# Moving the two latent score tiles of local attention behind the sixth score tile

### Which function is being tuned?

```python
x = x + 0.5 * _L0_ffn_ref(_layernorm(x), ...)
x = x + _L0_attn_ref(_layernorm(x), ...)
...
# in _L0_attn_ref
sc = jnp.einsum('bhnid,bhnjd->bhnij', Qb, Kw) / np.sqrt(D)      # 16 heads, window of 64
p = jax.nn.softmax(jnp.where(mask, sc, -jnp.inf), axis=-1)
out = jnp.einsum('bhnij,bhnjd->bhnid', p, Vw)
...
lsc = jnp.einsum('bhsd,bhnd->bhsn', GQ, GK) / np.sqrt(LAT_HD)   # 8 latent heads, 64 latents
lp = jax.nn.softmax(jnp.where(lmask, lsc, -jnp.inf), axis=-1)
rem = jnp.einsum('bhsn,bhnd->bhsd', lp, GV)
...
out = gl * local + gr * rem
return out @ w_out
```

### What was edited?

The latent tiles and their splits follow score tile 5 in place of score tile 3, on TensorE and on VectorE; the turning of their maxima follows score tile 6 in place of 4; the waits on buffers are set to fit. SyncE issues the eight transfers of the latent queries behind all transfers of features, in place of between the halves.

```diff
@@ -675,6 +675,7 @@
         VC = HD + 1
         NJ, NL_JOBS = 8, 2
         NST = NJ + NL_JOBS
+        AFTER = 5
 
         sd = sb("sd", [P, NT])
         shift = sb("shift", [P, NT])
@@ -787,11 +788,11 @@
             for kind in ("q", "k"):
                 for m in range(KD):
                     place_features(kind, m, 0)
-            for c in range(2):
-                place_latent(c)
             for kind in ("q", "k"):
                 for m in range(KD):
                     place_features(kind, m, 1)
+            for c in range(2):
+                place_latent(c)
             sp.wait_ge(s["pj_a"], acts(LAST_V))
             sp.dma_start(Vp[0:WIN, 1:TPB, :, :], V[WIN:P, 0:TPB - 1, :, :]).then_inc(s["vp"], 16)
             sp.dma_start(Vp[WIN:P, :, :, :], V[0:WIN, :, :, :]).then_inc(s["vp"], 16)
@@ -1036,7 +1037,7 @@
             evacuate(GATE_JOB)
             for n in range(NJ):
                 top(n)
-                if n == 3:
+                if n == AFTER:
                     latent_top(0)
                     latent_top(1)
                     split_latent()
@@ -1143,13 +1144,13 @@
                     if n == 1:
                         pe.wait_ge(s["pj_a"], acts(LAST_V - 1))
                         pe.wait_ge(s["pj_d"], dves(GATE_JOB))
-                    if n == 4:
+                    if n == AFTER + 1:
                         pe.wait_ge(s["lmax"], 1 + a)
-                    if n == 5:
+                    if n == AFTER + 2:
                         pe.wait_ge(s["lmax"], 3 + a)
                         if a == 1:
                             pe.wait_ge(s["lTe"], 2)
-                    if n in (2, 3) or n >= 6:
+                    if 2 <= n <= AFTER:
                         pe.wait_ge(s["smax"], 2 * n - 3 + a)
                     for c in (2 * a, 2 * a + 1):
                         mm(bank[:, c, :], L.identb[:, :], band[:, g, :, :].rearrange("p t x -> p (t x)"),
@@ -1180,7 +1181,7 @@
                 bank = Z if g else R
                 for c in range(4):
                     if c % 2 == 0:
-                        pe.wait_ge(s["smax"], 2 * (2 + g) + 1 + c // 2)
+                        pe.wait_ge(s["smax"], 2 * (AFTER - 1 + g) + 1 + c // 2)
                     mm(bank[:, c, :], lkeyed[0:32, 0, 0:P], later[:, 4 * g:4 * g + 4, :, :].rearrange("p t e n -> p (t e n)"), start=True,
                        stop=False, skip_group_check=True)
                 for c in range(4):
```

### What did one profiled run look like?

The page is one execution under the profiler, slowest core; times in us unless marked ns, Lnnn a source line. Parts: engine busy times, 40 slices in busy tenths (PEclk is TensorE's granted clock), DMA queues, the critical chain, the costliest instruction groups (busy, mean ns, idle before and its releaser), DMA issues. The chain is left out here.

```text
span 458.2 us, 13543 instructions; the slowest of 8 cores (451.1 to 458.2 us)
## 1 busy us (share of the span) xinstructions
PE 392.2 (86%) x5585; PEld 239.9 (52%) x5585; DVE 314.3 (69%) x555; ACT 231.4 (51%) x369; POOL 144.1 (31%) x221
## 2 busy tenths in 40 slices
PE   1599698868999989987699999977799999998965
PEld 1266355434457736643367799754354454542442
DVE  3687774779566667887946758899578778860055
ACT  3688353202555248844132353444566766767722
POOL 3011586000000005051000498836846326542000
PEclk9999999967999989989989999998699999998999
DMA  6930059920400028200004346578983964212001
GB/s 198 232 125 1 1 68 141 136 27 1 93 4 4 0 53 248 93 5 9 5 8 152 120 115 131 136 205 227 171 233 78 214 160 119 80 71 47 1 1 47
DMA packets 53969, 43.10 MB, mean 94 GB/s; under 512 B 31772, under 2 KB 49836, under 8 KB 53716
## 3 DMA queue, kind: packets, MB, share of 16 engines
q1 hardware_dynamic: 51988, 35.50, 35.6%
q0 software_dynamic: 1920, 6.74, 4.1%
HBM read 23.73 MB, written 12.91 MB: 80 GB/s over the span
## 5 line engine op out<-in xcount | busy, mean ns | idle before, releaser
L2523 DVE TENSOR_REDUCE a1c_nm<-a1c_S 128x1 f32<-128x1024 f32 x58 | 68.8, 1219 | 8.2 <-PE a1c_S L2577 8.2
L2447 ACT ACTIVATE a1c_PT<-a1c_ST 128x896 f32<-128x896 f32 x51 | 46.6, 914 | 11.4 <-PE a1c_ST L2577 11.0
L2465 ACT ACTIVATE a1c_Pb<-a1c_S,a1c_nm 128x192 f32<-128x192 f32 (+1 forms) x58 | 24.0, 414 | 24.9 <-DVE a1c_nm L2523 24.9
L2391 POOL TENSOR_TENSOR a1c_lt<-a1c_lt 128x256 f32<-128x256 f32 (+5 forms) x56 | 31.7, 566 | 4.4
L386 DVE TENSOR_TENSOR f_hlo<-f_h,f_hhi 128x512 f16<-128x512 f32 x32 | 23.7, 742 | 12.5 <-ACT f_hhi L250 11.6
L1682 POOL TENSOR_TENSOR a1p_dev<-a1p_edged 128x256 f32<-128x256 f32 x2 | 1.6, 776 | 96.3 <-DMA a1p_BDu<-in_ends_dram 96.2
L422 PE MATMUL f_psH<-f_xhi,sw1T 128*128 128x512 f16 x64 | 25.8, 403 | 3.9 <-DVE f_xlo L299 3.9
L441 PE MATMUL f_psY<-sw2T,f_hhi 128*128 128x256 f16 x112 | 26.0, 273 | 3.3 <-DVE f_hlo L386 3.3
L244 ACT ACTIVATE f_h<-f_psH,b,a 128x512 f32<-128x512 f32 x32 | 24.7, 773 | 7.2 <-PE f_psH L422 6.0
L441 PE MATMUL f_psY<-sw2T,f_hlo 128*128 128x256 f16 x112 | 26.0, 272 | 0.0
L863 ACT ACTIVATE a_PT<-a_R 128x1024 f32<-128x1024 f32 x20 | 19.4, 1022 | 13.0 <-PE a_R L1228 11.8
(11 more groups left out here) (396 smaller groups left out, 1027.5 us busy)
## 6 DMA issues: line engine op xcount, KB each, us to landing
a_band<-a1c_Pb POOLq DMA_DIRECT2D x16, 384.0 KB, 3.7
a_bias<-a1b_G SPq DMA_DIRECT2D x16, 192.0 KB, 3.8
a1c_Dt<-a_band SPq DMA_DIRECT2D x16, 126.0 KB, 3.6
a1c_Q<-a_qk SPq DMA_DIRECT2D x24, 64.0 KB
a1c_KL<-a_qk SPq DMA_DIRECT2D x24, 64.0 KB
a1c_KR<-a_qk SPq DMA_DIRECT2D x24, 64.0 KB
a1c_Gx<-a_bias SPq DMA_DIRECT2D x16, 96.0 KB, 3.5
a1c_Gx<-a_bias SPq DMA_DIRECT2D x16, 80.0 KB, 4.1
```

The costliest lines, as they stand in the source:

```text
L2391: add = lambda o, x, y: nc.gpsimd.tensor_tensor(o, x, y, ALU.add)
L2447: nc.scalar.activation(PT[:, (q + PLACE) % 8, 0:SPAN], place(q)[:, 0:SPAN], ACT.Exp).then_inc(s["exp"], 1)
L2465: nc.scalar.activation(Pb[:, band_slot(t), w0:GW], own_scores(t)[:, I * P - 32 + w0:I * P - 32 + GW], ACT.Exp, bias=nm[:, n % 2, col:col + ...
L2523: nc.vector.tensor_reduce(nm[:, n % 2, col:col + 1], own_scores(t), AX.X, ALU.max, negate=True).then_inc(s["max"], 1)
```

### How fast was the old version?

| | before |
|---|---|
| median of 3 runs | 460.87 us (459.23 to 470.34) |
| profiled execution, its own time | 459.89 us |
| its span, slowest core (core 2) | 458.2 us |
| spans of the 8 cores | 451.1 to 458.2 us |
| PE / PEld busy | 392.2 us (86%) / 239.9 us (52%) |
| DVE / ACT busy | 314.3 us (69%) / 231.4 us (51%) |
| POOL busy | 144.1 us (31%) |
| mean granted TensorE clock, core 2 | 0.954 |

### Faster or slower?

| | before | after |
|---|---|---|
| median of 13 runs each | 459.23 us | 457.35 us |
| lowest run | 457.64 us | 455.91 us |
| profiled execution, its own time | 459.89 us | 456.01 us; its span 454.3 us |
| spans of the 8 cores | 451.1 to 458.2 us | 451.6 to 454.3 us |
| PE / DVE busy, slowest core (2) | 392.2 / 314.3 us | 388.2 / 314.7 us |

What follows compares the result with a forecast made beforehand. VectorE's row maxima pace the score stage, 2.35 us a tile, unless TensorE falls behind. From 96.56 us, tile 5, two latent tiles, reductions, splits and waiting reach 115.9, 4.3 us later; taken as 3: 463.5 us, range 457.5 to 466.0.

Steps and rivals of the forecast that it cites:

- the stand: TensorE stops 2.86 us inside the second latent tile's 16 matmuls, VectorE idles 2.73 us; read as late instruction fetch.
- the low clock behind it: After the stand TensorE works at 1.2 GHz until about 106 us; a score tile takes it 2.9 us.
- The size of a latent tile at the low clock: In the score stage, about 3.9 us each: 1.91 of preloads, and the 1.07 for 16 matmuls doubled.
- the side that I gave: The changed kernel slower, by 3 us taken from a sum of 4.3 us: 463.5 us.
- Bytes and backlog stay, so the fetch should end at the same 96.56 us: In the score stage, the late instruction fetch ends at 96.56 us as before, since neither moved transfer ends the stand.
- the 115.9 us that I gave for the end of the last reduction: End of VectorE's last score-stage reduction, summed from 96.56 us; 4.3 us later than 111.57 before.
- the wait for the second half of the features: Before score tile 4: second-half features land earlier; no wait for them was counted.
- The other side that I named: Fetch comes before its block is needed; stand, clock loss and 2.73 us idle go, some 3.5 us: about 457.4 us.
- the clock loss: TensorE's slowdown to 1.2 GHz after the stand, taken to vanish with it, within some 3.5 us in all.

### Why was the prediction wrong?

The kernel became 1.9 us faster (459.23 to 457.35 us, ratio 0.9957); I had forecast 463.5 us, with 457.5 as the lower bound. The reason I gave: TensorE stands in the kernel before for late instructions, the stand stays at its time, and the low clock behind it then falls on both latent tiles, which makes the score stage some 3 us longer.

**The main cause of the gain** is that SyncE stops issuing for about 3 us. In the kernel before, 1 MB of latent queries went out at once behind the first features; in the new order the next features are not computed yet, so nothing is issued from 70.7 to 73.7 us. The queue in front of the DMA engines is shorter from then on: a 128 KB copy of keys lands 6.6 us after its issue, where it took 11.8 (core 2). The 16 KB instruction transfers then pass the busy DMA engines at 77 to 79 and 86 to 89 us instead of 80 to 83 and 92 to 96, and TensorE no longer stands 2.6 to 3.4 us for instructions in the middle of a tile, as it did on seven of eight cores; a first stand of 1.0 to 2.0 us, one block of instructions earlier, is gone too. A kernel with this pause alone, the engines' order untouched, took 457.15 us (0.9952 of before). The changed kernel with the pause filled again, by half of the latent queries, took 460.75 us (1.0052), and its instruction transfers were late again.

**What was right.** The stand was read rightly as late instructions: it moves with those transfers, and it is gone wherever they are early. The Trainium skill, page "Runtime: NRT & Kernel Launch", section on instruction fetch mechanics, says that an engine's sequencer fetches blocks of 16 KiB, 256 instructions, over a DMA queue of its own; the trace agrees, with packets of 0.02 MB and 253 matmuls and weight loads between the two stands. The same section of the Trainium skill calls the cost of a block boundary mostly hidden; here it was 2.9 us on core 2, with the DMA engines busy all the time. The size of a latent tile at the low clock was right: I had estimated 3.9 us, and the second one took 3.7 (97.76 to 101.47 us, core 2). Whether the slowdown would have come had the transfers stayed late is not shown. With the latent tiles moved and SyncE's order left as it was, the kernel took 465.55 us, on the side that I gave, but for a wait of 3.7 to 7.4 us for features and not for my reason: no second stand appeared.

**The step that failed** is "Bytes and backlog stay, so the fetch should end at the same 96.56 us", that is, the late instruction transfer ends when it ended before. The bytes stayed, the backlog did not; the transfer passed at 86.6 us on core 2 in place of 93.3, and the stand was gone. I had looked at how much is moved and when it must land, not at when SyncE can issue each part. SyncE's waits for query jobs grew from one of 4.1 us in all to two of 7.1: issue times depend on what is computed, and the second half of the features is computed late. From that one step the rest followed: the 115.9 us that I gave for the end of the last reduction assumed a stand that was gone. It ended at 111.0 us.

Two smaller slips stand beside it. I put the wait for the second half of the features at nothing, as they land earlier; but score tile 4 also comes earlier (89.7 us in place of 97.1 on core 2), and it waited for them on six of eight cores. And 3 us more than the 460.87 us that I started from is 463.9, not 463.5.

**The other side that I named** was this case: the stand goes, with its idle time and its clock loss, 3.5 us in all, and the kernel takes 457.4 us. That the time came out at 457.35 us is luck: the 3.5 us were taken from 460.87, a median of three runs, and 13 runs gave 459.23. The gain was 1.9 us. I had taken the clock loss to go with the stand. It did not: TensorE stands 1.1 to 2.3 us at the start of score tile 4, on most cores for the features, and waits for VectorE's reductions, and the mean clock from 82 to 112 us is 0.77 to 0.94 after, where it was 0.83 on seven of eight cores before. At the lower clock the latent tiles are late for VectorE (0.58, 1.28 and 1.53 us of idle time on core 2). The score stage fell from 29.3 to 27.5 us (medians of the cores), and not to the 24.6 of the one core of the kernel before that had no stand and ran at a mean clock of 0.99. The lower bound of the range, 457.5 us, lay beside this very case and not below it.

**The two halves of the change.** Neither pays alone: with the latent tiles moved on TensorE and VectorE alone the ratio was 1.0112, with SyncE's order of transfers changed alone 1.0055. Together they are 0.9957. As the traces read, the later latent tiles find their queries landed (TensorE waited 4.5 to 5.9 us for them where only the transfers were moved), and the earlier features serve score tile 4. But a kernel with neither, only the pause, does as well, and better on the middle core (451.9 us against 453.6). The moved tiles are thus not what brings the gain; they make the transfers' order bearable.

**Open.** Why the second transfer moves by 6 us or more where the pause is 3 us was not tried. The traces are in line with a chain, each transfer being asked for when the one before has come; the distance between the first two is 8 to 10 us after and 11 to 13 before.

### What carries over to other kernels?

A gap between two matmuls with no wait between them, at a time when the DMA engines are saturated, is a hint at late instructions: look for when the 16 KB instruction packets pass, on every core. When transfers are reordered, write down when each can be issued, not only its bytes and its deadline: a short pause in the issue of 4 MB of copies was worth 2 us here. Look at the time from issue to landing, too: it fell from 11.8 to 6.6 us here on core 2, while the DMA engines moved 137 GB/s in both kernels. And part a two-sided change before explaining it: here the half that moved the tiles cost 1.1% when it stood alone.

### What did the runs show of the hardware?

While the queue was full of 1 KB copies, a one-packet instruction transfer passed some 8 to 13 us after the one before it; once the copies had ended, the next passed after 4.4 us (93.3 and 97.7 us on core 2 before). TensorE went on 3.3 us after the packet's start (81.6 to 84.88 and 93.3 to 96.56 us on the same core).

In the kernel before, TensorE's clock fell to 1.2 GHz within the stand of 2.9 us (granted clock 1.00 from 95.0 to 95.4 us and 0.50 from 95.6 to 96.5, core 2) and stayed there for about 10 us, with TensorE busy for 8.8 of the 9.6 us from 96.5 to 106.1. A score tile then took 2.9 us where VectorE reduces one in 2.35, so TensorE was the slower of the two for as long as the clock was low. After the change, shorter waits (1.20 and 1.02 us of idle time in a stage where it waits for VectorE at every tile) went with the same mean of 0.83 on that core, and with the pause alone, where that stand is gone, the mean was 0.83 to 0.89 on the eight cores.
